# A four-stage transformer kernel: token rows as bf16 halves, turned by DMA, with expert loads issued by GpSimd

## The diff under test

Token rows are kept as 1024 bf16 values, 512 high halves and 512 low halves. ScalarE (`rows_hi`) and VectorE (`rows_lo`) make them from `tn`, which now has one buffer. SyncE's DMA transpose turns them into `tTh` for the shared experts and, in `mixture`, turns each tile of `tokens_sorted` straight into `xT`. TensorE still transposes `tn` for the logits; it no longer transposes x in `mixture`. Loads of experts 4 to 15 move from SyncE's queue to GpSimd's, and the loads of x from ScalarE's to SyncE's.

```diff
-        back = WcT[:].rearrange("p a c n -> p (a c n)").bitcast(F32).rearrange("p (q n) -> p q n", q=4)
+        rows = [r.xT[:, 1].rearrange("p c s -> p (c s)"), c.sb("rows1", [P, 2 * D], BF16)[:]]
+        back = WcT[:].rearrange("p a c n -> p (a c n)").rearrange("p (q n) -> p q n", q=4)
...
                 if u == 0:
-                    pe.wait_ge(s_ur, u_at["prep", b, TB - 1])
+                    for q in range(2):
+                        pe.wait_ge(s_tt[q], 16 * 2 * (b + 1))
...
                     t = TB * b + i
-                    sp.wait_ge(s_tn, t + 1)
-                    sp.dma_start(io.tn[t * P:(t + 1) * P, :], tn[:, i % 2, :]).then_inc(s_tst[i % 2], 16)
+                    sp.wait_ge(s_tl, t + 1)
+                    if b >= 2 and i == 0:
+                        sp.wait_ge(s_w, w_at["unit", b - 2, UPS - 1][0])
+                    sp.dma_start_transpose(tTh[:, b % 2].rearrange("p a c s -> p (a c) s")[:, :, i * P:(i + 1) * P],
+                                           rows[i % 2]).then_inc(s_tt[i % 2], 16)
+                    sp.dma_start(io.tn[t * P:(t + 1) * P, :], rows[i % 2]).then_inc(s_tst[i % 2], 16)
...
+            for q in range(2):
+                sp.dma_start_transpose(r.xT[:, q], io.xs[q * P:(q + 1) * P, :]).then_inc(r.s_x[q], 16)
...
+            def rows_hi(b, i):
+                t = TB * b + i
+                act.wait_ge(s_tn, t + 1)
+                if t >= 2:
+                    act.wait_ge(s_tt[i % 2], 16 * (t // 2))
+                    act.wait_ge(s_tst[i % 2], 16 * (t // 2))
+                act.activation(rows[i % 2][:, 0:D], tn[:, 0, :], ACT.Copy).then_inc(s_th, 1)
...
+                if t:
+                    dve.wait_ge(s_u, u_at["prep", (t - 1) // TB, (t - 1) % TB])
+                    dve.wait_ge(s_tl, t)
+                dve.tensor_scalar(tn[:, 0, :], k.X[:, t, :], k.mv[:, t, 0:1], rstd[:, t:t + 1], ALU.subtract, ALU.mult).then_inc(s_tn, 1)
+
+            def rows_lo(b, i):
                 dve.wait_ge(s_th, TB * b + i + 1)
+                dve.tensor_tensor(rows[i % 2][:, D:2 * D], tn[:, 0, :], rows[i % 2][:, 0:D], ALU.subtract).then_inc(s_tl, 1)
...
+            def load_x(i, q):
+
+                sp.wait_ge(s_b, i - 1)
+                sp.dma_start_transpose(r.xT[:, q], io.xs[bass.ds(i * P, P), :]).then_inc(s_x[q], 16)
+
             for e in range(2, SLOTS):
                 load_expert(sp, io, r, e, e)
-            with sp.Fori(0, (NE - SLOTS) // SLOTS) as j:
-                for u in range(SLOTS):
-
-                    end = sp.value_load(r.ends_i[0:1, bass.ds(SLOTS * j + u, 1)], min_val=1, max_val=MAX_TILES)
-                    sp.wait_ge(s_y_ps, end)
-                    load_expert(sp, io, r, SLOTS * j + SLOTS + u, u)
+            n = pairs(sp)
+            with sp.Fori(0, n + 1) as j:
+                for q in range(2):
+                    load_x(2 * j + 2 + q, q)
...
-            for slot in range(2, SLOTS):
-                lower_expert(pool, r, slot, 1)
-            with pool.Fori(0, NE // SLOTS - 1) as j:
-                for slot in range(SLOTS):
-                    lower_expert(pool, r, slot, j + 2)
+            def load(e, u, j=0):
+
+                end = pool.value_load(r.ends_i[0:1, bass.ds(e, 1)], min_val=1, max_val=MAX_TILES)
+                pool.wait_ge(s_y_ps, end)
+                pool.tensor_tensor(passed[:, u:u + 1], k.mhalf[:, 0:1], k.mhalf[:, 0:1], ALU.mult)
+                load_expert(pool, io, r, e + SLOTS, u, s_later)
...
+            with pool.Fori(1, NE // SLOTS - 1) as j:
+                for u in range(SLOTS):
+                    load(SLOTS * j + u, u)
+                    lower_expert(pool, r, (u + 3) % SLOTS, j + (1 if u > 0 else 0), loaded=s_later)
...
                     pe.wait_ge(r.s_lo, 2 * e + 2)
-                    pe.wait_ge(s_xh, i + 1)
-                    pe.wait_ge(s_xl, i + 1)
+                    pe.wait_ge(s_x[q], 16 * use)
...
                     up(psB[q], q, slot, W3, s_b)
-                    if more:
-                        turn_x(i + 1, 1 - q, use)
...
-    xs = nc.dram_tensor("tokens_sorted", (MAX_TILES * P, D), F32, kind="Internal").ap()
+    xs = nc.dram_tensor("tokens_sorted", (MAX_TILES * P, 2 * D), BF16, kind="Internal").ap()
...
-    tn = nc.dram_tensor("tokens_normed", (B * S, D), F32, kind="Internal").ap()
+    tn = nc.dram_tensor("tokens_normed", (B * S, 2 * D), BF16, kind="Internal").ap()
```

More of the change, by code:

```diff
@@ L893, in attend_and_share @@
         s_pv, s_raw, s_sum, s_add, s_att = (c.sem(n) for n in ("pv_ps", "pv_read", "sums_inverse", "halves_added", "attention"))
-        s_ah, s_th, s_tf = c.sem("aT_hi"), c.sem("tT_hi"), c.sem("tT_whole")
+        s_ah, s_th, s_tl = c.sem("aT_hi"), c.sem("rows_hi"), c.sem("rows_lo")
+        s_tt = [c.sem(f"rows_turned{i}") for i in range(2)]
         s_tn, s_bc = c.sem("tn"), c.sem("bias_loaded")
@@ L899, in attend_and_share @@
         s_mr, s_nmh, s_ones = c.sem("means_scaled"), c.sem("negmax_hi"), c.sem("key_ones")
-        s_shift, s_ex, s_both, s_rank, s_dest = (c.sem(n) for n in ("shifted", "chances", "choices", "ranks_ps", "slots"))
+        s_route = c.sem("routing")
+        SHIFTED, CHANCES, CHOICES, RANKS, PLACES = range(1, 6)
         s_dve = c.sem("vector_order")
@@ L1064, in prep @@
                 for j in range(DC):
-                    last = nc.tensor.transpose(out[:, j, :], tn[:, i % 2, j * P:(j + 1) * P], k.ident[:])
+                    last = nc.tensor.transpose(out[:, j, :], tn[:, 0, j * P:(j + 1) * P], k.ident[:])
                 last.then_inc(s_u, 1)
@@ L1071, in logits @@
                     pe.wait_ge(s_gate, 16)
-                pe.wait_ge(s_tf, t + 1)
+                pe.wait_ge(s_ur, u_at["prep", b, i])
                 pe.wait_ge(s_lg, t)
@@ L1210, in _ @@
             unit(last - 1, 9, psS[0])
-            pe.wait_ge(s_both, 1)
+            pe.wait_ge(s_route, CHOICES)
             nc.tensor.matmul(psR, k.below[:], both, start=True, stop=True)
-            nc.tensor.matmul(psC, k.onesb[:], both, start=True, stop=True).then_inc(s_rank, 1)
+            nc.tensor.matmul(psC, k.onesb[:], both, start=True, stop=True).then_inc(s_route, 1)
             unit(last - 1, 10, psS[1])
@@ L1253, in _ @@
             sp.wait_ge(s_one, 1)
-            for dram, first in ((io.xs, 0), (io.ys, NE)):
+            for dram, first, zero in ((io.xs, 0, zeros.bitcast(BF16)), (io.ys, NE, zeros)):
                 for i in range(first, MAX_TILES, TB):
                     sp.dma_start(dram[i * P:(i + TB) * P, :].rearrange("(k p) d -> p k d", p=P),
-                                 zeros.unsqueeze(1).broadcast_to((P, TB, D))).then_inc(k.s_zero, 16)
+                                 zero.unsqueeze(1).broadcast_to((P, TB, dram.shape[1]))).then_inc(k.s_zero, 16)
             for b in range(B):
@@ L1277, in _ @@
             sp.wait_ge(k.s_zero, 16 * ZEROED)
+            for q in range(4):
+                sp.wait_ge(s_list[q], 16 * 2 * NT // 4)
+            sp.wait_ge(s_u, u_at["prep", B - 1, TB - 1])
+            for q in range(2):
+                sp.dma_start_transpose(r.xT[:, q], io.xs[q * P:(q + 1) * P, :]).then_inc(r.s_x[q], 16)
         @block.gpsimd
@@ L1382, in _ @@
             pool.wait_ge(k.s_zero, 16 * ZEROED)
-            pool.wait_ge(s_dest, 1)
+            pool.wait_ge(s_route, PLACES)
             for t in range(NT):
@@ L1450, in prepared @@
                 out = turned_in("prep", b, i)
-                act.activation(tT[:], out, ACT.Copy).then_inc(s_tf, 1)
+                act.activation(tT[:], out, ACT.Copy).then_inc(s_ur, 1)
                 if b == B - 1 and i:
                     read_logits(t - 1)
-                if b >= 2:
-                    act.wait_ge(s_w, w_at["unit", b - 2, UPS - 1][0])
-                act.activation(tTh[:, b % 2, 0, :, i * P:(i + 1) * P], out, ACT.Copy).then_inc(s_th, 1)
+            def rows_hi(b, i):
[5 more added lines that the diff above has]
+                act.activation(rows[i % 2][:, 0:D], tn[:, 0, :], ACT.Copy).then_inc(s_th, 1)
             def read_logits(t):
@@ L1511, in slot @@
                     turned_q(G + 3, h - 2)
+                if b and 6 <= s < 6 + TB:
+                    rows_hi(b - 1, s - 6)
                 if ahead:
@@ L1549, in _ @@
             up_read(last - 1, 2)
+            rows_hi(last, 0)
             prepared(last, 0)
+            rows_hi(last, 1)
             prepared(last, 1)
             up_read(last - 1, 4)
+            rows_hi(last, 2)
             prepared(last, 2)
+            rows_hi(last, 3)
             prepared(last, 3)
@@ L1556, in _ @@
             up_read(last - 1, 6)
-            act.wait_ge(s_shift, 1)
-            act.activation(prob, prob, ACT.Exp).then_inc(s_ex, 1)
+            act.wait_ge(s_route, SHIFTED)
+            act.activation(prob, prob, ACT.Exp).then_inc(s_route, 1)
             up_read(last - 1, 8)
@@ L1564, in _ @@
             hidden_hi(last, len(SC) - 1)
[L1565 to L1568, removed]
         @block.vector
@@ L1619, in normed @@
```

(110 more changed lines are left out.)

## The program it belongs to

```python
x = x + tanh(g_xattn[0]) * similarity_softmax(layernorm(x), ctx)
x = x + tanh(g_ffn[0]) * quantised_ffn(layernorm(x))
x = x + tanh(g_xattn[1]) * grouped_attention(layernorm(x), ctx, ctx)
x = x + tanh(g_ffn[1]) * moe(layernorm(x))

def swiglu(t, wa, wb, wo):
    return (silu(t @ wa.T) * (t @ wb.T)) @ wo.T

def moe(t):                                   # t: 2048 x 512
    scores = softmax(t @ gate_w.T)
    weights, indices = top_k(scores, 2)
    y = 0
    for e in range(16):
        w_e = sum(where(indices == e, weights, 0.0))
        y = y + swiglu(t, w1[e], w3[e], w2[e]) * w_e
    return y + swiglu(t, sw1, sw3, sw2)       # shared experts
```

## The kernel as it stood

| what | value |
|---|---|
| median of 3 runs (lowest to highest) | 1246.68 us (1245.38 to 1249.98) |
| the profiled execution's own time / its span | 1246.33 us / 1244.6 us |
| TensorE busy over the span | 1017.1 us (82%) |
| stage 945 to 1196 us (experts): TensorE / GpSimd busy | 235.90 / 93.57 us of 251 |
| the same stage: granted clock (share of full) / DMA share | 0.99 / 0.51 |
| expert tiles walked (loads of token rows) | 40 |
| ScalarE copy of 128x512 from PSUM to bf16 halves | 597 ns |
| GpSimd split of an expert: large part / remainder | 6.58 us / 1.04 us |

### Profiler output for the unedited kernel

One profiled execution on the slowest core, in us unless ns is written; L12 is line 12 of the kernel. 1 busy time (PEld: TensorE's weight loads), 2 busy tenths in 40 slices (PEclk: granted clock), 3 DMA queues, 4 the chain that ended last, 5 costly groups with the idle time before them and its releaser, 6 DMA issues. The chain is left out here.

```text
span 1244.6 us, 21811 instructions
## 1 busy us (share of the span) xinstructions
PE 1017.1 (82%) x7454; PEld 561.1 (45%) x7455; DVE 689.9 (55%) x1301; ACT 622.1 (50%) x1060; POOL 598.8 (48%) x586
## 2 busy tenths in 40 slices
PE   4660289999958988799999999989889999999910
PEld 2330144444424554555555555444346656555600
DVE  3989588888756976555655552465322222222225
ACT  1773468888746996667666556121123333323300
POOL 1100202333214996978687689535542240476055
PEclk9975599999966999799999999989899999999955
DMA  8303051111149920000000000414656352786157
GB/s 307 162 0 135 0 246 42 61 41 61 41 83 386 387 66 1 35 15 9 11 26 2 1 27 10 140 68 159 229 168 221 128 163 92 250 311 215 68 166 255
DMA packets 87575, 149.02 MB, mean 120 GB/s; under 512 B 23504, under 2 KB 41680, under 8 KB 86608
## 3 DMA queue, kind: packets, MB, share of 16 engines
q1 hardware_dynamic: 69184, 108.35, 25.0%
q10 hardware_dynamic: 13200, 22.95, 5.6%
q0 software_dynamic: 5120, 16.78, 4.2%
HBM read 92.20 MB, written 55.85 MB: 119 GB/s over the span
## 5 line engine op out<-in xcount | busy, mean ns | idle before, releaser
L1581 DVE TENSOR_REDUCE mid_mx<-mid_psM 128x1 f32<-128x512 f32 x256 | 167.9, 683 | 37.6 <-PE mid_psM L983 35.9
L1851 POOL TENSOR_TENSOR routed_place<-routed_place 128x3840 bf16<-128x3840 f32 (+1 forms) x22 | 106.3, 4842 | 163.0 <-DMA routed_place<-in_w2T 163.0
L1426 ACT ACTIVATE routed_place<-mid_psS 128x512 f32<-128x512 f32 x256 | 148.5, 601 | 62.5 <-PE mid_psS L994 61.4
L1288 POOL TENSOR_TENSOR routed_place<-routed_place 128x512 bf16<-128x512 f32 x161 | 167.5, 1070 | 6.0 <-ACT routed_place L1426 6.0
L551 PE MATMUL ffn_psG<-first_wgv,ffn_hqT 128*128 128x512 bf16 x512 | 118.4, 386 | 1.4 <-ACT ffn_hqT L607 1.4
L983 PE MATMUL mid_psM<-mid_KT,routed_place 96*128 96x512 bf16 x256 | 105.4, 414 | 11.9 <-DVE mid_mx L1581 8.2
L994 PE MATMUL mid_psS<-routed_place,mid_KT 98*128 98x512 bf16 x256 | 101.3, 399 | 4.0 <-ACT routed_place L1426 3.2
L2066 DVE TENSOR_TENSOR moe_hT<-moe_psH,moe_hT 128x256 bf16<-128x256 f32 x40 | 17.0, 425 | 145.9 <-ACT moe_hT L2023 145.9
L1966 PE MATMUL moe_psY<-routed_place,moe_hT 128*128 x360 | 88.6, 390 | 6.3 <-issue 3.8
L1946 PE MATMUL moe_psA<-routed_place,moe_xT 128*128 x480 | 81.6, 319 | 4.2 <-DVE moe_xT L2062 3.4
L1288 POOL TENSOR_TENSOR mid_E_lo<-routed_place 128x512 bf16<-128x512 f32 (+1 forms) x79 | 81.5, 1061 | 2.1 <-ACT routed_place L1426 2.1
(11 more groups left out here) (271 smaller groups left out, 2172.2 us busy)
## 6 DMA issues: line engine op xcount, KB each, us to landing
tokens_sorted<-mid_hT SPq DMA_DIRECT2D x12, 1024.0 KB, 13.9
routed_place<-in_w1T SPq DMA_DIRECT2D x16, 704.0 KB, 4.7
routed_place<-in_w3T SPq DMA_DIRECT2D x16, 704.0 KB, 6.7
routed_xin<-tokens_sorted ACTq DMA_DIRECT2D x40, 256.0 KB, 2.7
experts_out<-moe_y ACTq DMA_DIRECT2D x40, 256.0 KB, 3.3
first_raw<-in_w_gvT SPq DMA_DIRECT2D x4, 2048.0 KB, 14.8
experts_out<-mid_hT SPq DMA_DIRECT2D x8, 1024.0 KB, 14.1
routed_place<-in_w2T SPq DMA_DIRECT2D x16, 512.0 KB, 7.9
```

What stands on the lines that cost most here:

```text
L1288: pool.tensor_tensor(E_lo[n % 3][:, c0:c1], E[n % 3][:, c0:c1], E_hi[n % 3][:, c0:c1], ALU.subtract).then_inc(s_elp, 1)
L1426: act.activation(E[n % 3][:, j * CH:(j + 1) * CH], psS[q % 3][:], ACT.Exp, scale=HEAD_SCALE).then_inc(s_e, 1)
L1581: dve.tensor_reduce(mx[:, G % 2, h, i:i + 1], psM[n % 2][:], AX.X, ALU.max, negate=True).then_inc(s_mx, 1)
L1851: last = eng.tensor_tensor(r.wlo[:, slot, at], r.w[:, slot, at], r.whi[:, slot, at], ALU.subtract)
```

## On the chip

Run time stayed within half a per cent, down by 0.25%.

| what | before | after |
|---|---|---|
| median of 12 runs each (lowest to highest), us | 1245.41 (1243.27 to 1249.98) | 1242.83 (1239.53 to 1246.88) |
| ratio after to before, 95% interval | | 0.9975, 0.9964 to 0.9986 |
| span of the profiled execution, us | 1244.6 | 1241.5 |
| TensorE busy over the span, us | 1017.1 | 1004.9 |
| GpSimd busy over the span, us | 598.8 | 638.9 |

What follows compares the result with a forecast made beforehand. The prediction took TensorE to set the pace in the expert stage. From 1246.7 us it subtracted 22.6 us for removed x transposes and related waits and added 7 us of losses, giving about 1231 us, range 1214 to 1264.

Steps and rivals of the forecast that it cites:

- Removing TensorE's transposes of x: Expert stage: dropping the fp32 transposes between up-projection B and down-projection Y saves 0.44 us a tile, 17.6 us over 40 tiles.
- loop borders: Expert stage: a tile across a border takes 7.27 us, not 6.46; 3 us allowed for its wait on the x row load.
- the first tile: Expert stage start: transpose, copy and subtraction no longer precede the first up-projection A; 2 us allowed as gain.
- GpSimd's loads are hidden: Expert stage: 4.4 us of issues plus 6.6 and 1.0 us of splits, 12 us per expert, fit beside TensorE's 15 us.
- The series of copy, subtraction and normalisation: Shared experts' tail: with one token buffer, four tiles each gain about 1.3 us, a loss of 5 us.
- The third x load: Expert stage start: this token-row load queues behind the loads of experts 2 and 3 on one queue, a loss of 2 us.
- the sum: Whole kernel: 1246.7 us less 22.6 us of gains plus 7 us of losses, about 1231 us.
- The feared slow transposing load: Expert stage: up-projection A waits for it; 9.7 us loses the whole gain, 11 us gives about 1275 us; slower: 0.23.

## Looking back

### Why the prediction was wrong

The forecast was 1231 us with a range from 1214 to 1264 and a chance of 0.66 for a gain over 0.5%; the time fell in the range, but only 0.25% was gained (ratio 0.9975, 0.9964 to 0.9986), an outcome that had been given a chance of 0.11. The range was 50 us wide; that it held is luck, as the losses that made the difference had been put at nothing or too low. The main cause of the measured outcome: the expert stage did become faster by what the removed transposes cost, and most of that was given back, by GpSimd, which now both waits for an expert's end to issue loads and splits weights (8.6 us), by the single buffer of normed tokens after the last batch (7.1 us), and by a late load of token rows at the start of the expert stage (4.7 us).

- *Removing TensorE's transposes of x saves 0.44 us a tile, and 5 us more at loop borders and at the first tile: 22.6 us.* Nearly right in size, with one row misread. In the 34 tiles that nothing disturbed the time from one up-projection A to the next fell by 0.58 us on average, 19.6 us in all: 14.3 us from the transposes (6.46 to 6.04 us, 0.42 a tile), the rest from the extra time that the forecast put down to a loop border. The loop takes two tiles a round, but in the kernel before the extra stood at 12 of 36 tiles, at distances of 1 to 7 tiles, each time in a tile that began 6 to 7 us after SyncE started one of the 12 later expert loads (loads at 934.25, 954.43 and 987.99 us, long tiles from 940.35, 960.55 and 993.74); in the first of them the transposes of x stood 0.40 us for the row load. That was a hint, ahead of the change, that weight loads and token rows hinder each other. The first A came 1.3 us sooner after the shared experts, where 2 us had been allowed.
- *GpSimd's loads are hidden: 12 us of work per expert against some 15 us of TensorE.* This is the step that failed. The work per expert was even less (2.8 us of issues and 7.6 us of splits), but a mean per expert does not show in which order an engine meets its waits. GpSimd stood 32 us waiting for the end of one long expert, with another expert still to split. From that end (1053.9 us) TensorE had 30.4 us of work until it needed the third split from there (1084.3). GpSimd had three sets of issues and three splits to do by then, 31.2 us, and stood another 2.98 us for the end of a further expert; TensorE waited 5.84 us, and with the granted clock of 0.50 after the wait that made 8.6. Another order of the same work moved the stall to a later tile and gave 1.0026 instead of 0.9975. With the loads on SyncE again, those of the token rows on ScalarE's queue, and GpSimd left with the splits, no tile waited for GpSimd and the ratio was 0.9915.
- *The series of copy, subtraction and normalisation after the last batch costs 5 us.* Right in kind, too small: 7.1 us. TensorE's three waits for normed rows alone were 6.2 us, and the granted clock in that stretch was 0.74 instead of 0.93. Not all of it is the series: with only VectorE's third normalisation moved ahead of another instruction of its queue, the trace got 3.35 us back, though the times (0.9969) do not tell that kernel from the change. With two buffers and VectorE's old order the stretch became 10.0 us shorter than in the changed kernel, 4.2 us shorter than before the change, and the ratio 0.9873. So, had the buffer stayed double, this term would have been a gain; that it comes from the reads of PSUM that ScalarE and VectorE no longer make was not tested by itself.
- *The third x load queues behind weights on one queue: 2 us.* It cost 4.7 us, and the queue was not the reason: with the weights on another queue the wait was 3.73 us instead of 3.06. The load landed in 8.6 us instead of 3.4, issued while the DMA engines moved 280 to 435 GB/s, almost all of it weights; that this traffic is the cause is argued from the trace, as no run took it away.
- *Missing from the sum:* by the last batch the changed kernel was 2.5 us behind. One wait of 2.7 us, of the shared experts' first unit for rows turned by DMA, is there in the timeline, but right behind it the delay is 0.75 us; the rest grew over the next two batches, and its cause stays open.
- *The feared slow transposing load* did not come: 3.4 us against 2.7, far below the 9.7 us that would have cost the gain. The Trainium skill's page "Advanced Engine Details and Errata", section "X-Bar Transpose (TRN2)", says that such DMAs are as fast as regular ones. The trace agrees only roughly: for the same 256 KB they took 0.7 us longer at the median (3.4 against 2.7), and at most 8.6 us against 6.1.

With the two buffers and the loads put back on SyncE together, the kernel took 1224.62 us (ratio 0.9841): what the forecast counted on was there, and what it sized at 7 us of losses was about 23 (8.6, 7.1, 4.7 and 2.5), of which runs traced the first two to their causes.

### What to carry to other kernels

Before work is moved to an engine with idle time, write down the order in which that engine will meet its waits, for the longest and the shortest case, and not the mean of its busy time: a load that waits for another engine holds every split behind it. When a value gets a new reader, ask what a second buffer was for; here, taking it away put ScalarE, VectorE and TensorE in a chain, and TensorE waited 6.2 us for it. A DMA moved off a path still competes for the DMA engines, so price it in the stretch with the heaviest traffic (here 8.6 us to land instead of 3.4).

### What the runs showed of the hardware

A transposing DMA of 128 rows of 1024 bf16 values occupied SyncE's queue for 1.23 us (median) and landed in 3.0 to 8.6 us (median 3.4), where the plain fp32 load of the same size held ScalarE's queue for 0.34 us and landed in 2.5 to 6.1 (median 2.7). A plain expert load of 704 KB cost GpSimd 0.75 to 0.79 us to issue (medians), less than a gather of 128 rows (a mean of 1.06 us in the changed kernel).
